# Splitting every values product of an attention step into two halves

## What was changed

The set of kinds of side job that make a position `WHOLE` becomes empty, so no position is in it and each product of a step wider than 128 queries runs as two pieces, one in each turn.

```diff
-WHOLE_JOBS = {"xt", "q", "k", "v", "at", "proj", "up", "down", "turn", "spread", "out"}
+WHOLE_JOBS = set()
```

## The computation

```python
x = x + _L0_attn_ref(_layernorm(x, axis=-1), L0_attn_w_qkv, L0_attn_w_o, L0_attn_log_scale)
x = x + _L0_ffn_ref(_layernorm(x, axis=-1), L0_ffn_w1, L0_ffn_b1, L0_ffn_w2, L0_ffn_b2)
x = x + _L1_attn_ref(_layernorm(x, axis=-1), L1_attn_W_q, L1_attn_W_k, L1_attn_W_v, L1_attn_W_o)
x = x + _L1_ffn_ref(_layernorm(x, axis=-1), L1_ffn_w_gate, L1_ffn_w_up, L1_ffn_w_down)
...
scores = jnp.einsum('bhqd,bhkd->bhqk', q, k) / math.sqrt(D_HEAD)
scores = jnp.where(causal[None, None], scores, -jnp.inf)
attn = jax.nn.softmax(scores, axis=-1)
out = jnp.einsum('bhqk,bhkd->bhqd', attn, v)
```

## The kernel as it stood

| | |
|---|---|
| median of 3 runs | 1033.15 us (1024.9 to 1037.51) |
| profiled execution | 1031.72 us, span 1030.0 us |
| TensorE matmuls busy | 919.7 us (89%) |
| VectorE busy | 782.2 us (76%) |
| ScalarE busy | 682.1 us (66%) |
| GpSimd busy | 330.0 us (32%) |
| granted TensorE clock, mean | 0.937 of full speed |

### Its profile

The page is one execution under the profiler, slowest core; times in us unless marked ns, Lnnn a source line. Parts: engine busy times, 40 slices in busy tenths (PEclk is TensorE's granted clock), DMA queues, the critical chain, the costliest instruction groups (busy, mean ns, idle before and its releaser), DMA issues.

```text
span 1030.0 us, 20433 instructions
## 1 busy us (share of the span) xinstructions
PE 919.7 (89%) x8093; PEld 328.6 (32%) x8093; DVE 782.2 (76%) x965; ACT 682.1 (66%) x1341; POOL 330.0 (32%) x558
## 2 busy tenths in 40 slices
PE   3379899998989998999999898989999999999985
PEld 1123332433233322332233323323333232333342
DVE  7865866689767898769987777897888879875123
ACT  2135667664756875758878675676887768888751
POOL 7655876351624112442010262510101110010320
PEclk9668989998989998989999999999999999999897
DMA  4221110010002000000000100200000000000000
GB/s 115 63 61 28 36 50 14 1 51 14 2 1 63 2 2 1 1 10 24 2 2 2 33 1 2 63 1 11 3 2 2 1 11 2 2 3 2 2 11 11
DMA packets 22024, 18.17 MB, mean 18 GB/s; under 512 B 2665, under 2 KB 21801, under 8 KB 21929
## 3 DMA queue, kind: packets, MB, share of 16 engines
q1 hardware_dynamic: 19384, 15.21, 5.3%
q10 hardware_dynamic: 2544, 1.65, 0.6%
HBM read 2.76 MB, written 1.05 MB: 4 GB/s over the span
## 4 chain that ended last, share of the span: by engine, by line
PE 60%; DVE 18%; POOL 11%; issue 5%; ACT 4%; ACTq 1%; DMA 0%; POOLq 0%; DVEq 0%
PE ps L710 21%; PE ps L681 13%; DVE max_parts L947 12%; PE ps L659 9%; PE ps L663 4%; PE ps L802 3%; ACT probs L1112 3%; PE ps L742 2%; POOL x_norm L489 2%; PE ps L787 1%; PE ps L792 1%; POOL probs L1303 1%; PE ps L777 1%; POOL ln_tmp L475 1%; PE ps L729 1%
## 5 line engine op out<-in xcount | busy, mean ns | idle before, releaser
L1112 ACT ACTIVATE probs<-ps 128x512 f32<-128x512 f32 (+2 forms) x1152 | 588.8, 574 | 197.1 <-PE ps L681 187.0
L947 DVE TENSOR_REDUCE max_parts<-ps 128x2 f32<-128x1024 f32 (+1 forms) x512 | 586.2, 1185 | 91.8 <-PE ps L659 58.8
L710 PE MATMUL ps<-probs,v_cols 128*32 128x256 f32 (+2 forms) x4136 | 342.2, 410 | 1.6 <-POOL probs L1303 1.5
L659 PE MATMUL ps<-k_rows,q_rows 48*128 48x512 bf16 (+3 forms) x832 | 162.6, 365 | 16.1 <-DVE max_parts L947 10.7
L681 PE MATMUL ps<-q_rows,k_rows 50*128 50x512 bf16 (+3 forms) x832 | 161.6, 359 | 7.7 <-ACT probs L1112 4.8
L1303 POOL TENSOR_SCALAR_AFFINE_SELECT probs<-probs 128x512 f32<-128x512 f32 x128 | 81.3, 637 | 234.3 <-ACT probs L1112 234.1
L710 PEld LDWEIGHTS ps<-probs,v_cols 128*32 128x32 f32 x4136 | 88.0, 109 | 149.6 <-issue 88.7
L681 PEld LDWEIGHTS ps<-q_rows,k_rows 50*128 50x128 bf16 x832 | 43.5, 94 | 184.6 <-ACT probs L1112 137.0
L681 PE MATMUL ps<-q_rows,k_rows_early 50*128 50x512 bf16 (+1 forms) x448 | 96.9, 370 | 4.0 <-ACT probs L1112 2.3
L940 DVE TENSOR_REDUCE max_parts<-ps 128x4 f32<-128x1024 f32 (+1 forms) x64 | 61.2, 957 | 45.5 <-PE ps L663 45.3
L659 PE MATMUL ps<-k_rows_early,q_rows 48*128 48x512 bf16 (+3 forms) x448 | 92.2, 361 | 1.9 <-DVE max_parts L947 1.3
(11 more groups left out here) (191 smaller groups left out, 744.8 us busy)
## 6 DMA issues: line engine op xcount, KB each, us to landing
q_rows<-qs_terms SPq DMA_DIRECT2D x96, 64.0 KB
k_rows<-ks_terms SPq DMA_DIRECT2D x48, 64.0 KB
k_rows<-ks_terms ACTq DMA_DIRECT2D x24, 64.0 KB
k_rows_early<-ks_terms SPq DMA_DIRECT2D x24, 64.0 KB
x_res<-in_L_attn_x SPq DMA_DIRECT2D x4, 256.0 KB, 6.7
q_rows<-neg_max_rows SPq DMA_DIRECT2D x64, 4.0 KB
out_x<-x_res SPq DMA_DIRECT2D x4, 256.0 KB, 2.3
w_t<-in_L_ffn_w SPq DMA_DIRECT2D x2, 256.0 KB, 3.9
```

The costliest lines, as they stand in the source:

```text
L659: last = pe.matmul(PS[:, bank + e, at:at + w], Q[rows, b, 2 * g + pair, P * q:P * (q + 1)], k[rows, 2 * g + pair, 0:w], start=True, stop=( ...
L710: last = pe.matmul(PS[32 * j:32 * (j + 1), O_BANK, q0 + lo:q0 + hi], VX[:, l, kt, v:v + 32], PR[:, s, at + lo:at + hi], start=(kt == 0 and ...
L947: dve.tensor_reduce(MX[:, c, q, 2 * pair:2 * pair + 2], PS[:, 2 * (use % 2):2 * (use % 2) + 2, 0:w], AX.X, ALU.max).then_inc(m_read, 1)
L1112: act.activation(PR[:, slot + i, 0:w_all], PS[:, E_BANK0 + use % E_BANKS, 0:w_all], ACT.Exp, scale=SCALE)\
```

## Timing with the edit

Slower: a run takes 0.71% more time than it did.

The changed kernel takes 1040.6 us (median of 22 runs, 1035.82 to 1047.46) against 1035.74 us before (median of 22, 1024.9 to 1045.87). The ratio is 1.0071, 95% interval 1.0045 to 1.0096: slower by about 7 us (0.0071 x 1035.74 = 7.4 us). The profiled span grows from 1030.0 to 1037.3 us, and TensorE's busy time from 919.7 to 926.5 us; span less busy time, its idle time, is 110.3 us before and 110.8 us after.

The account below looks back on a forecast made before the run. TensorE was taken to set the pace: about 12 us of added work, partly hidden behind VectorE and with small new waits, leaves 8 us, so 1033 us becomes 1041 us, range 1028 to 1051.

Parts of the forecast that it names:

- TensorE sets the pace, so added work shows: From 82 to 1000 us TensorE is busy nearly throughout; its waits on VectorE's reductions are short, 12.0 and 7.9 us.
- A split adds 0.14 us, 12 us in all: Values product on TensorE: two halves cost 1.14 us against 1.00 us whole; 80 splits give 11 us, narrow ones about 12.
- Waits on VectorE would come up behind the shorter stretch: After the second maxima, a 1.19 us reduction has about 1.1 us of TensorE work over it; waits of a tenth us.
- ScalarE has slack: ScalarE gets its second pair of scores later, but was said to have slack; no size given.
- 8 us of the 12 us are left: Of about 12 us added TensorE work, part is hidden where VectorE is later, small waits may come up; 8 us remain.
- The way to end not slower, that most of 19.9 us of waits on reductions goes: Rival: the half between the two maxima gives VectorE time, most reduction waits go, about 1025 us; no chance of its own.

## Review

### Why the prediction was right, and where its steps were not

The main cause: the change makes TensorE come to the values product from other work 75 more times (each is called an entry below), and an entry costs about 0.14 us. Added up over the timeline, the products took 323.8 us of TensorE's stream after the change and 313.2 us before: 10.6 us, where 75 x 0.14 = 10.5 us. With the same two pieces per product but nothing between them, the kernel took 1031.81 us against 1032.7 us before (ratio 0.9986, interval 0.9964 to 1.0008) and the sum was 313.9 us. That the second pair of scores comes later can be the smaller part only: the profiled span of the changed kernel is 7.6 us longer than that of this kernel, at the same granted clock of 0.934, and 5.3 us of them are busy time of TensorE (926.5 and 921.2 us). The other 2.3 us are idle time, which the later pair may have cost.

**TensorE sets the pace, so added work shows: right.** The product's sum grew by 10.6 us and the profiled span by 7.3 us. About 3 us came back elsewhere: the time at the scores, work and waits together, fell from 170.3 to 167.1 us. It is no net saving of waits, as TensorE's idle time was 110.3 us before and 110.8 us after. The granted clock does not make the difference: its mean was 0.934 in the profile of the changed kernel and also in that of the kernel with the pieces together, with 1037.3 and 1029.7 us of span.

**A split adds 0.14 us, 12 us in all: right size, wrong unit.** The prediction took 2 x 0.57 - 1.00 us as the price of a second piece. It is the price of an interruption. Two pieces of 256 columns back to back took 1.00 us to the start of what followed, as one of 512 did. So the 16 split products with nothing between their halves cost nothing, and 12 us become 10.6 us. The term scaled over a wide range: with the 75 products of 512 columns cut into four pieces apart the sum grew by 29.6 us for 209 entries, and with no product split at all it fell by 21.6 us for 154 entries less. In both kernels waits and switches elsewhere came on top: they took 38.4 and 32.8 us more than before.

The Trainium skill, page "TensorE: Matmul & The Clock Gate", section "Step-by-step: what each phase is for", says that in a stream the drain of one matmul overlaps the fill of the next, and that one standing alone cannot hide it. The trace fits this for the pieces back to back (1.00 us for two of 256). The halves that took 0.57 us each did not stand alone, as other matmuls came directly before and behind them, and no run here shows which phase the 0.14 us is. The Trainium skill, page "Perfetto Trace Analysis", section "Matmuls", has larger matmuls as the more efficient ones when possible. Here two pieces of 256 columns took the same 1.00 us as one of 512 as long as nothing came between.

**Waits on VectorE would come up behind the shorter stretch: wrong.** TensorE's wait on the reductions before the maxima fell from 12.0 to 8.3 us, and that before the output transposes hardly moved (7.9 to 7.8 us). Over all places where TensorE waits for the reductions, the waits fell from 26.8 to 24.8 us. So the half that now stands between the first and the second maxima seems to have given VectorE more than the shorter stretch behind took from it; no run took the two apart.

**ScalarE has slack: only for a short delay.** The scores' wait on the exponentials rose from 7.1 to 10.1 us in the change. How little slack there is shows with the whole product moved ahead of the second pair: no entry more, 23.7 us of such waits, and a ratio of 1.0365 (1.0332 to 1.0398).

**8 us of the 12 us are left: right in size (about 7 us), by another balance.** The expected form was 12 us, some hidden and some added on VectorE. Measured were 10.6 us and about 3 us given back; that the two came out near 8 us together is in part luck, as the waits that were forecast on VectorE did not come up and the one on ScalarE grew. The total also depends on the cut. With the same 75 entries the kernel was slower by 4.5 us with 128 columns first, about 7 us with 256 and 12.9 us with 384. Those runs were made at different times, and the intervals of the first two overlap (1.0025 to 1.0062 and 1.0045 to 1.0096). With 384 columns first nothing is given back, as 12.9 us are more than the 10.5 us of the entries. What gives the 3 us back is not settled.

**The way to end not slower, that most of 19.9 us of waits on reductions goes: it went 3.8 us of that way** (12.0 + 7.9 to 8.3 + 7.8 us), too little against 10.6 us, and the scores' longer wait on the exponentials took 3.0 us of it back.

### What to carry to other kernels

When TensorE alternates between kinds of matmul, price a split by how often it comes to a kind anew, not by the number of pieces: take it from two starts in the timeline, once with other work between and once back to back. Then look at who is fed from the gap. Here a half between the pairs pays for itself where no side job stands there: without it the kernel took 32.8 us more, and the scores waited 44.8 us for the exponentials instead of 7.1 us. It costs where a side job stands there already.

### What the runs showed of the hardware

- An fp32 product of 256 columns (four heads, eight records) held TensorE for 0.57 us between other matmuls, but two in a row for 1.00 us: 2 x 0.57 - 1.00 = 0.14 us are paid once per stretch and not once per piece.
- The bf16 side pays at a switch as well: a pair of scores of 512 columns held TensorE for 0.23 us ahead of maxima of the same kind and for 0.32 us ahead of the product (this in the kernel with four pieces of 128 columns apart).
- Moving all of a product ahead of the second pair made the kernel 37.7 us slower with no instruction more, where one half ahead cost 7 us; at most 2% (about 20 us) had been expected.
